# A fused attention and MLP block on 8 cores: the order of two token tiles between attention and inner layer, and the order of spills and weight loads

## The chip, the cores and the metric

The kernel runs on the 8 cores of one Trainium2 chip, every core with the same program on its own share of the tokens. The time is device microseconds of the slowest core. Engines are named as the profile does: PE is TensorE, DVE is VectorE, ACT is ScalarE, POOL is GpSimd, SP is SyncE (which here only issues DMAs).

## What is computed

A sandwich-norm block: attention with ALiBi slopes and a causal mask between two layer norms, then a gated MLP with integer weights between two layer norms, each added to its input.

```python
x = x + layernorm(attention(layernorm(x)))    # x: 4 x 512 x 1024, 32 heads of 32
x = x + layernorm(mlp(layernorm(x)))          # silu(x Wg * sg) * (x Wu * su), then Wd * sd; inner width 2752
layernorm(v) = (v - mean(v)) / sqrt(var(v) + 1e-5)
```

Arithmetic is in float32; the kernel gets that precision out of TensorE by splitting operands into a high and a low part and by summing two or three products.

## The kernel before, in words

Two cores share one of the 4 sequences. Each computes keys and values for all 512 positions (4 tiles of 128) and owns two tiles of queries (`OWN`, here slots 0 and 1, the "token tiles" 0 and 1 below).

**Attention.** Projections of queries and keys are made in 16 items (8 groups of 4 heads, for each a query item and a key item). The weights of an item are loaded by SP (`load_wqk`, ring of three raw tiles `w_raw`), split by POOL into `w_hi` and `w_lo` (`split_wqk`), and used by PE (`queries_keys`). ACT takes the product out of PSUM (`qk_f`), POOL splits it (`split_qk`, `qk_parts`), SP writes the two parts to DRAM (`spill`: one DMA for the high part, one for the low part, each behind its own wait) and reads them back in a layout by head (`gather`, into `q_stack` and `k_stack`). SP issues everything from one queue in program order. Ahead of the loop over the heads stand four turns (`PRE`), one item each; in the loop there is a turn every second head. A turn of SP is: `load_wqk(item + RING)`, `spill(item)`, then (in the loop, perhaps, a load of output weights) `gather(item)`. `load_wqk` waits until the matmuls of the item three before have ended. The first scores (line 561) wait for the stacks of group 0.

**Between attention and inner layer.** The output projection writes four PSUM banks, `o_bank[t][n]`, for token tile t and half n of the 1024 columns; `att_done` counts them. Then for each tile t:

- DVE: `attention_stats(t, h)` for both halves (line 1069), `attention_root(t)` (aggregate, `var_eps`, line 1075);
- POOL: the root `rstd` (line 1216, `inverse_roots`), then the mean of x1 (`mean_of_x1`, line 1313);
- DVE: `residual(t)`, two halves of x1 = x + rstd * attention (line 917), counted by `res_added`;
- ACT: a bias out of the mean (line 857), then a square with accumulation for each half (line 862), counted by `sq_done`;
- DVE: `second_root(t)` (line 1088), POOL: its root;
- DVE: `normalized(t)`, two halves of y (line 1098), counted by `y_ready[t]`;
- PE: eight transposes of y (line 605), ACT: high parts `yt_hi` (line 806), DVE: low parts `yt_lo` (line 923);
- POOL: x1 gets its shift added (`shift_of`, line 1223, and line 1326), which is needed only at the very end.

PE runs filler matmuls (`keep_warm`, line 613), 14 ahead of tile 0's transposes and 6 ahead of tile 1's; their result is not used. The gate/up matmuls (line 635) start when the high parts of tile 1's first half are there, since they take both tiles at once. Each engine runs its instructions in program order, so the order written out in `_(dve)` and `_(pool)` is the schedule.

**Inner layer.** 22 weight tiles (`load_hidden`): gate and up weights in `gu_raw`, down weights in `wd_raw`, a ring of six raw tiles. ACT makes high parts (`gu_high`, `wd_high`), DVE looks at each raw tile for its largest value (`look`, line 983), PE does gate/up for tile j and down for tile j - 2. The two weight tiles loaded first (`EARLY`) are split before the norm stage.

Of the kernel before, what the change touches and what calls it, by code (L numbers as in the profile page):

```python
# [9 lines left out]
ALU, ACT, AX = mybir.AluOpType, mybir.ActivationFunctionType, mybir.AxisListType  # L10
# [11 lines left out]
SLOTS = len(OWN)  # L22
# [6 lines left out]
N = 512  # L29
OH = DIM // N  # L30
# [19 lines left out]
EARLY = 2  # L50
RAW, GU_RING, WD_RING, H_RING = 6, 4, 8, 8
LAG, LATE = 2, 8
KEEP_WARM = (14, 6)
EPS = 1e-5
SCALE = HD ** -0.5
EXACT = 1 << 12
# [3 lines left out]
FIRST_NORM = TT  # L60
# [24 lines left out]
def build(nc, x, mask_in, k_rows, q_rows, w_qk, w_v, b_qk, b_v, w_out, b_out,  # L85
# [6 lines left out]
    with ctx:  # L92
# [13 lines left out]
        def sem(name):  # L106
            return ctx.enter_context(nc.semaphore(name))
# [10 lines left out]
        rstd = sb("rstd", [P, STATS], F32)  # L118
# [3 lines left out]
        x1_mean = sb("x1_mean", [P, SLOTS], F32)  # L122
# [49 lines left out]
        x1 = [sb(f"x1_{t}", [P, DIM], F32, at=qk_at + 4 * KB * t) for t in range(SLOTS)]  # L172
# [6 lines left out]
        res = [sb(f"res{t}", [P, DIM], F32, at=stack_at + 4 * KB * t) for t in range(SLOTS)]  # L179
# [5 lines left out]
        yt_hi = sb("yt_hi", [P, KC, QW], F32R, at=probs_at)  # L185
        yt_lo = sb("yt_lo", [P, KC, QW], F32R, at=probs_at + 8 * KB)
# [14 lines left out]
        o_bank = [[bank[7], bank[0]], [bank[1], bank[2]]]  # L201
        gu_bank = bank[3:7]
        y_banks = [bank[5:7], [bank[7], bank[0]]]
# [31 lines left out]
        att_done, res_added = sem("att_done"), sem("res_added")  # L235
# [3 lines left out]
        y_ready = [sem(f"y_ready{t}") for t in range(SLOTS)]  # L239
        y_tr, yt_hi_ready, yt_lo_ready = sem("y_tr"), sem("yt_hi_ready"), sem("yt_lo_ready")  # L240
# [34 lines left out]
        def _(sp):  # L275
            def load_wqk(n):

                wait(sp, qk_done, n - RING + 1)
                sp.dma_start(w_raw[n % RING][:], w_qk[n // 2, n % 2]).then_inc(w_loaded[n % RING], 16)
# [6 lines left out]
            def spill(item):  # L286


                g, s = divmod(item, 2)
                b = g % 2  # L290

                wait(sp, stacked[s][b], STACK[s] * (g // 2))
                sp.wait_ge(qk_hi_ready[s], g + 1)
                sp.dma_start(qk_dram[s][b][:, 0, :], qk_parts[s][:, 0, :].bitcast(F32)).then_inc(hi_spilled[s][b], 16)
                sp.wait_ge(qk_lo_ready[s], g + 1)
                sp.dma_start(qk_dram[s][b][:, 1, :], qk_parts[s][:, 1, :].bitcast(F32)).then_inc(lo_spilled[s][b], 16)
# [36 lines left out]
            for b in range(2):  # L333
                sp.dma_start(k_stack[b][3 * HD:3 * HD + 2, :, :].rearrange("p h t -> p (h t)").bitcast(F32),
                             k_rows_dram).then_inc(rows_k, 16)
            for item in range(PRE):
                load_wqk(item + RING)
                spill(item)
                gather(item)

            for m in range(HEADS):

                item = (m + QK_LEAD) // ITEM_STEPS - 1
                turn = m > 0 and m % ITEM_STEPS == 0 and item < 2 * GROUPS
                if turn:
                    if item + RING < 2 * GROUPS:
                        load_wqk(item + RING)
                    spill(item)
                c = m - WO_FIRST
                if 0 <= c < KC:  # L350

                    sp.wait_ge(v_done, 2 * TT)
                    sp.dma_start(wo_raw[:, c, :], w_out[c]).then_inc(wo_loaded[c], 16)
                if turn:
                    gather(item)
                if m == VHEADS + 2:

                    sp.wait_ge(av_done, VHEADS)
                    sp.dma_start(bo_row[:], b_out).then_inc(bo_loaded, 16)
# [521 lines left out]
        def _(dve):  # L881
# [32 lines left out]
            def scale_add(dst, src, norm, other):  # L914

                n = norm % STATS
                return nc.vector.scalar_tensor_tensor(dst, src, rstd[:, n:n + 1], other, ALU.mult, ALU.add)

            def low_half(banks, hi, lo, t, k, ready, done):
                dve.wait_ge(ready, 2 * t + k + 1)  # L920
                at = (slice(None), slice(4 * k, 4 * k + 4), slice(t * P, (t + 1) * P))
                src = banks[k][:].rearrange("p (c t) -> p c t", c=4)
                nc.vector.tensor_tensor(lo[at], src, hi[at].bitcast(F32), ALU.subtract).then_inc(done, 1)

            def low_rows(banks, hi, lo, t, ready, done):
                for k in range(2):
                    low_half(banks, hi, lo, t, k, ready, done)
# [91 lines left out]
            for m in range(LAST):  # L1019
# [15 lines left out]
                if 0 <= m - 3 < HEADS:  # L1035

                    n = m - 3
# [10 lines left out]
                for i in range(SLOTS):  # L1048
                    if 0 <= m - 1 < HEADS:
                        n = m - 1  # L1050
                        dve.wait_ge(pt_hi_ready, SLOTS * n + i + 1)
                        at = (slice(None), slice(PT_START[i], PT_START[i] + WIDTH[i] // P), slice(None))
# [14 lines left out]
            def attention_stats(t, h):  # L1067
                dve.wait_ge(att_done, OH * t + h + 1)
                return nc.vector.bn_stats(bn[:, (FIRST_NORM + t) % STATS, h, :], o_bank[t][h][:])

            def attention_root(t, ins):
                n = (FIRST_NORM + t) % STATS
                link(ins)
                link(nc.vector.bn_aggr(mean_var[:, n, :], bn[:, n].rearrange("p a s -> p (a s)")))
                nc.vector.tensor_scalar(var_eps[:, n:n + 1], mean_var[:, n, 1:2], EPS, None, ALU.add).then_inc(var_ready, 1)

            def residual(t):
                dve.wait_ge(rstd_ready, FIRST_NORM + t + 1)
                dve.wait_ge(res_loaded[t], 16)
                for n in range(OH):  # L1080
                    at = slice(n * N, (n + 1) * N)
                    scale_add(x1[t][:, at], o_bank[t][n][:], FIRST_NORM + t, res[t][:, at]).then_inc(res_added, 1)

            def second_root(t):

                n = (SECOND_NORM + t) % STATS
                dve.wait_ge(sq_done, OH * (t + 1))
                nc.vector.scalar_tensor_tensor(var_eps[:, n:n + 1], sq_sum[:, t, 0:1], EPS, sq_sum[:, t, 1:2],
                                               ALU.add, ALU.add).then_inc(var_ready, 1)

            def normalized(t):
                n = (SECOND_NORM + t) % STATS
                dve.wait_ge(rstd_ready, SECOND_NORM + t + 1)
                dve.wait_ge(x1_mean_ready, t + 1)
                dve.wait_ge(res_added, OH * (t + 1))
                for h in range(OH):
                    at = slice(h * N, (h + 1) * N)
                    nc.vector.tensor_scalar(res[t][:, at], x1[t][:, at], x1_mean[:, t:t + 1], rstd[:, n:n + 1],
                                            ALU.subtract, ALU.mult).then_inc(y_ready[t], 1)

            attention_stats(0, 0)
            attention_root(0, attention_stats(0, 1))
            attention_stats(1, 0)
            residual(0)
            attention_root(1, attention_stats(1, 1))
            second_root(0)
            residual(1)
            normalized(0)
            second_root(1)
            low_half(y_banks[0], yt_hi, yt_lo, 0, 0, yt_hi_ready, yt_lo_ready)  # L1110
            normalized(1)
            low_half(y_banks[0], yt_hi, yt_lo, 0, 1, yt_hi_ready, yt_lo_ready)
            low_rows(y_banks[1], yt_hi, yt_lo, 1, yt_hi_ready, yt_lo_ready)
            norms[0] = OUT_NORM
            for j in range(EARLY):
                for w in range(3):
# [92 lines left out]
        def _(pool):  # L1209
            norms = [0]  # L1210

            def inverse_roots(count):
                for _ in range(count):
                    n = norms[0] % STATS
                    pool.wait_ge(var_ready, norms[0] + 1)
                    nc.gpsimd.tensor_tensor(rstd[:, n:n + 1], var_eps[:, n:n + 1], neg_half[:], ALU.pow).then_inc(rstd_ready, 1)  # L1216
                    norms[0] += 1
# [53 lines left out]
            for m in range(LAST):  # L1271
                g, hh = divmod(m, HPG)
                item = (m + QK_LEAD) // ITEM_STEPS - 1
# [34 lines left out]
            def mean_of_x1(t):  # L1308

                n = (FIRST_NORM + t) % STATS  # L1310
                pool.wait_ge(rstd_ready, FIRST_NORM + t + 1)
                pool.wait_ge(x_mean_ready, t + 1)
                nc.gpsimd.tensor_scalar(x1_mean[:, t:t + 1], mean_var[:, n, 0:1], rstd[:, n:n + 1], x_mean[:, t:t + 1],
                                        ALU.mult, ALU.add).then_inc(x1_mean_ready, 1)

            inverse_roots(1)
            mean_of_x1(0)
            inverse_roots(2)
            mean_of_x1(1)
            inverse_roots(1)  # L1320
            for t in range(SLOTS):

                shift_of(FIRST_NORM + t, 0, t).then_inc(x1_shift_ready, 1)
                pool.wait_ge(x1_shift_ready, t + 1)
                pool.wait_ge(y_ready[t], OH)
                nc.gpsimd.tensor_scalar(x1[t][:], x1[t][:], shift[:, 0, t:t + 1], 1.0, ALU.add, ALU.mult).then_inc(x1_ready, 1)
            finish(0)
            pool.wait_ge(w_peak_ready, 1)
# [66 lines left out]
```

## Time and profile before

| | |
|---|---|
| Time, median of 3 runs | 360.13 us (359.92 to 360.81) |
| The profiled execution | 359.31 us, span of its slowest core 357.5 us (core 0; all cores 356.3 to 357.5) |
| PE busy | 331.9 us, 93% of the span |
| DVE, ACT, POOL busy | 247.5 us (69%), 212.2 us (59%), 133.1 us (37%) |
| PE, 40 slices in tenths | `1799999999999999999979997899999999999991` |
| Chain that ended last | PE 75%, DVE 9%, DMA 4%, ACT 4%, issue 3%, POOL 3% |
| Largest line of the chain | PE line 635 (gate/up) 23%, then line 464 (projections) 15% |

The slices are equal parts of the span; a digit is the busy share of PE in tenths, and 9 means 90% or more. The 7 and 8 in the middle (slices 25 and 26, 214 to 232 us) are where attention ends and the norm stage runs. The chain goes back from the last instruction to what released each step. The busy share is an average; the gaps themselves are read from the timelines and waits. A timeline row gives start, duration, engine, line, operation, output<-input, and in brackets the idle time before it with its releaser; rows of one kind in a row are merged (x2 with the whole duration).

### The profile page before, as it was taken

Reading aid. Unit: us, or ns where it says so; the run is one execution under the profiler, and the core shown is the slowest. Engines: PE = TensorE matmul, PEld = TensorE weight load, DVE = VectorE, ACT = ScalarE, POOL = GpSimd, SP = SyncE. Lnnn points to the kernel's source line nnn. Section 1 sums busy time; section 2 is a strip of 40 time slices with the busy share of each in tenths; the row PEclk is TensorE's granted clock in tenths of the full one; section 3 lists DMA queues with packets and bytes.
Section 4 is the critical chain, followed back from the end, with each engine's and each line's share of the span. In section 5 each row is a group of like instructions: output and inputs, shape, how many; then the busy total and the mean of one; then the engine's idle time right before and its main releaser. Section 6 shows DMA issues by size and latency. Waiting matters only on the chain.

```text
span 357.5 us, 6092 instructions; the slowest of 8 cores (356.3 to 357.5 us)
## 1 busy us (share of the span) xinstructions
PE 331.9 (93%) x2116; PEld 294.6 (82%) x2116; DVE 247.5 (69%) x457; ACT 212.2 (59%) x369; POOL 133.1 (37%) x117
## 2 busy tenths in 40 slices
PE   1799999999999999999979997899999999999991
PEld 1578888888898888898868876799999999999980
DVE  4496144546566656868787868899977686778655
ACT  1532153556465657677889866748867566576322
POOL 0659369735366552759868402300000000000002
PEclk9999999999999999999999999999999999999997
DMA  6993386577354353768789143999999998830003
GB/s 190 317 309 134 121 214 158 159 250 206 94 151 144 137 160 105 203 226 202 242 220 334 59 169 112 295 317 344 335 346 341 361 323 279 297 124 2 0 3 122
DMA packets 25276, 72.43 MB, mean 203 GB/s; under 512 B 3429, under 2 KB 8693, under 8 KB 22550
## 3 DMA queue, kind: packets, MB, share of 16 engines
q1 hardware_dynamic: 25242, 71.99, 63.7%
q8 instruction: 19, 0.31, 0.4%
q14 instruction: 15, 0.12, 0.1%
HBM read 64.64 MB, written 7.42 MB: 202 GB/s over the span
## 4 chain that ended last, share of the span: by engine, by line
PE 75%; DVE 9%; DMA 4%; ACT 4%; issue 3%; POOL 3%; SPq 0%; DVEq 0%; ACTq 0%; POOLq 0%
PE bank L635 23%; PE bank L464 15%; PE bank L672 10%; PE bank L440 9%; PE bank L588 6%; PE bank L569 5%; PE bank L511 4%; PE bank L561 3%; POOL wv_lo L1236 2%; DMA k_stack<-qk_dram 2%; DVE probs L1028 2%; ACT pt_hi L777 1%; DMA qk_dram<-qk_parts 1%; DVE o_lo L1016 1%; DVE bn L896 1%
## 5 line engine op out<-in xcount | busy, mean ns | idle before, releaser
L1216 POOL TENSOR_TENSOR rstd<-var_eps,neg_half 128x1 f32<-128x1 f32 x10 | 5.5, 550 | 148.2 <-DVE var_eps L899 131.9
L1053 DVE TENSOR_TENSOR pt_lo<-bank,pt_hi 128x256 fp32r<-128x256 f32 x64 | 35.5, 558 | 25.2 <-ACT pt_hi L777 23.9
L983 DVE TENSOR_REDUCE w_max<-gu_raw 128x1 f32<-128x1024 int32 (+1 forms) x44 | 52.2, 1190 | 0.0
L635 PE MATMUL bank<-yt_hi,gu_hi 128*128 128x256 f32 x344 | 48.2, 283 | 0.3 <-ACT yt_hi L806 0.3
L635 PE MATMUL bank<-yt_lo,gu_hi 128*128 128x256 f32 x344 | 48.3, 283 | 0.0
L635 PEld LDWEIGHTS bank<-yt_hi,gu_hi 128*128 128x128 f32 x344 | 45.5, 191 | 2.1 <-issue 0.5
L794 ACT ACTIVATE gu_hi<-gu_raw 128x1024 fp32r<-128x1024 int32 (+1 forms) x44 | 45.0, 1030 | 1.9 <-DMA gu_raw<-in_w_gu 1.2
L1028 DVE CUSTOM_DVE_ANT_0 probs<-bank,mask 128x256 f32<-128x256 f32 x64 | 33.0, 553 | 18.7 <-PE bank L561 18.6
L635 PEld LDWEIGHTS bank<-yt_lo,gu_hi 128*128 128x128 f32 x344 | 44.3, 192 | 0.0
L770 ACT ACTIVATE probs<-probs,neg_max 128x256 f32<-128x256 f32 x64 | 37.4, 610 | 8.7 <-DVE neg_max L1028 7.4
L1243 POOL TENSOR_TENSOR w_lo<-w_raw,w_hi 128x1024 fp32r<-128x1024 f32 x16 | 38.5, 2409 | 1.3
L672 PE MATMUL bank<-wd_hi,h_hi 128*128 128x512 f32 x88 | 33.8, 391 | 0.0
L672 PE MATMUL bank<-wd_hi,h_lo 128*128 128x512 f32 x84 | 33.0, 392 | 0.0
L777 ACT ACTIVATE pt_hi<-bank 128x256 fp32r<-128x256 f32 x64 | 29.3, 486 | 5.9 <-PE bank L569 4.7
L588 PE MATMUL bank<-pt_hi,v_st 128*96 128x128 f32 (+1 forms) x128 | 27.9, 259 | 3.0 <-DVE o_t L1043 3.0
L758 ACT ACTIVATE av_lo<-bank 32x256 f32<-32x256 f32 x32 | 12.0, 375 | 27.5 <-PE bank L588 27.0
L818 ACT ACTIVATE silu_g<-bank,scale_gu 128x256 f32<-128x256 f32 (+1 forms) x22 | 10.4, 472 | 29.7 <-PE bank L635 29.7
L569 PE MATMUL bank<-ident,probs 128*128 128x128 f32 x192 | 27.1, 273 | 0.9 <-DVE pt_lo L1053 0.9
L464 PE MATMUL bank<-xt_hi,w_lo 128*128 128x512 f32 (+1 forms) x128 | 27.9, 345 | 0.0
L464 PE MATMUL bank<-xt_hi,w_hi 128*128 128x512 f32 (+1 forms) x128 | 27.8, 344 | 0.0
L464 PE MATMUL bank<-xt_lo,w_hi 128*128 128x512 f32 (+1 forms) x128 | 26.9, 337 | 0.0
L983 DVE TENSOR_REDUCE w_max<-wd_raw 128x1 f32<-128x1024 int32 x22 | 26.8, 1217 | 0.0
(108 smaller groups left out, 685.4 us busy)
## 6 DMA issues: line engine op xcount, KB each, us to landing
gu_raw<-in_w_gu SPq DMA_DIRECT2D x21, 1024.0 KB, 11.3
wd_raw<-in_w_down SPq DMA_DIRECT2D x22, 512.0 KB, 12.6
w_raw<-in_w_qk SPq DMA_DIRECT2D x16, 512.0 KB, 4.9
k_stack<-qk_dram SPq DMA_DIRECT2D x24, 256.0 KB, 5.7
wv_raw<-in_w_v SPq DMA_DIRECT2D x8, 512.0 KB, 12.4
qk_dram<-qk_parts SPq DMA_DIRECT2D x16, 256.0 KB, 2.4
wo_raw<-in_w_out SPq DMA_DIRECT2D x8, 512.0 KB, 5.7
q_stack<-qk_dram SPq DMA_DIRECT2D x24, 128.0 KB
```

Source lines behind the costliest of these rows:

```text
L464: mm = nc.tensor.matmul(dst, ws[:, c, :], src, start=(r == 0), stop=(r == PASSES * KC - 1))
L569: tr = nc.tensor.transpose(tr_bank[i][:, j * P:(j + 1) * P], probs[(m - 1) % 2][:, START[i] + j * P:START[i] + (j + 1) * P], ident[:])
L588: mm = nc.tensor.matmul(av_bank[0:3 * HD, slots[0] * P:QW].rearrange("p (t q) -> p t q", q=P), v_st[half][:, kb, hv // 2, parts, :].rearra ...
L635: mm = nc.tensor.matmul(dst, ws[:, w if whole else 0, c, :], ys[:, c, :], start=(k == 0 and c == 0 and (whole or w == 0)), stop=(k == (2 i ...
L672: mm = nc.tensor.matmul(o_bank[t][n][:], hs[:, t * P:(t + 1) * P], ws[:, n * N:(n + 1) * N], start=(j == 0 and k == 0), stop=(ends and k = ...
L770: nc.scalar.activation(pr, pr, ACT.Exp, bias=neg_max[:, m % 2, i:i + 1], scale=-1.0).then_inc(exp_done, 1)
L777: nc.scalar.activation(pt_hi[n % 2][:, PT_START[i]:PT_START[i] + WIDTH[i] // P, :], tr_bank[i][:, 0:WIDTH[i]].rearrange("p (j q) -> p j q" ...
L794: nc.scalar.activation(gu_hi[j % GU_RING][at], gu_raw[n][at], ACT.Copy).then_inc(gu_hi_ready, 1)
L983: nc.vector.tensor_reduce(w_max[:, 3 * j + w:3 * j + w + 1], src, AX.XY if w < 2 else AX.X, ALU.max, apply_absolute_value=True).then_inc(s ...
L1028: nc.vector.tensor_tensor_reduce(out=probs[m % 2][:, at], in0=s_bank[i][:, 0:WIDTH[i]], in1=mask[:, at], scale=1.0, scalar=3e38, op0=ALU.a ...
L1053: nc.vector.tensor_tensor(pt_lo[n % 2][at], tr_bank[i][:, 0:WIDTH[i]].rearrange("p (j q) -> p j q", q=P), pt_hi[n % 2][at].bitcast(F32), A ...
L1243: nc.gpsimd.tensor_tensor(w_lo[n][:], w_raw[n][:], w_hi[n][:].bitcast(F32), ALU.subtract).then_inc(w_lo_ready[n], 1)
```

## The change

It has three parts.

1. In SP's queue, `spill(item)` is issued ahead of `load_wqk(item + RING)`, in the four turns ahead of the loop and in the turns of the loop.
2. In DVE's order, `residual` and `normalized` are split by halves. The second half of tile 0's residual moves behind tile 1's root; both halves of tile 1's residual move ahead of tile 0's second root; the second root of tile 1 moves between the halves of tile 0's normalization; all low parts move behind tile 1's normalization. In POOL's order the mean of tile 1 is computed ahead of the second root of tile 0, and the wait for y of both tiles moves ahead of the shifts of x1.
3. The filler matmuls are 18 and 2 instead of 14 and 6.

```diff
-KEEP_WARM = (14, 6)
+KEEP_WARM = (18, 2)
...
             for item in range(PRE):
+                spill(item)
                 load_wqk(item + RING)
-                spill(item)
                 gather(item)
...
                 if turn:
+                    spill(item)
                     if item + RING < 2 * GROUPS:
                         load_wqk(item + RING)
-                    spill(item)
...
-            def residual(t):
+            def residual(t, n):
                 dve.wait_ge(rstd_ready, FIRST_NORM + t + 1)
                 dve.wait_ge(res_loaded[t], 16)
-                for n in range(OH):
-                    at = slice(n * N, (n + 1) * N)
-                    scale_add(x1[t][:, at], o_bank[t][n][:], FIRST_NORM + t, res[t][:, at]).then_inc(res_added, 1)
+                at = slice(n * N, (n + 1) * N)
+                scale_add(x1[t][:, at], o_bank[t][n][:], FIRST_NORM + t, res[t][:, at]).then_inc(res_added, 1)
...
-            def normalized(t):
+            def normalized(t, h):
...
             attention_stats(1, 0)
-            residual(0)
+            residual(0, 0)
             attention_root(1, attention_stats(1, 1))
+            residual(0, 1)
+            for h in range(OH):
+                residual(1, h)
             second_root(0)
-            residual(1)
-            normalized(0)
+            normalized(0, 0)
             second_root(1)
-            low_half(y_banks[0], yt_hi, yt_lo, 0, 0, yt_hi_ready, yt_lo_ready)
-            normalized(1)
-            low_half(y_banks[0], yt_hi, yt_lo, 0, 1, yt_hi_ready, yt_lo_ready)
-            low_rows(y_banks[1], yt_hi, yt_lo, 1, yt_hi_ready, yt_lo_ready)
+            normalized(0, 1)
+            for h in range(OH):
+                normalized(1, h)
+            for t in range(SLOTS):
+                low_rows(y_banks[t], yt_hi, yt_lo, t, yt_hi_ready, yt_lo_ready)
...
-            inverse_roots(1)
-            mean_of_x1(0)
-            inverse_roots(2)
-            mean_of_x1(1)
-            inverse_roots(1)
+            for t in range(SLOTS):
+                inverse_roots(1)
+                mean_of_x1(t)
+            inverse_roots(SLOTS)
+            for t in range(SLOTS):
+                pool.wait_ge(y_ready[t], OH)
             for t in range(SLOTS):
 
                 shift_of(FIRST_NORM + t, 0, t).then_inc(x1_shift_ready, 1)
                 pool.wait_ge(x1_shift_ready, t + 1)
-                pool.wait_ge(y_ready[t], OH)
```

## Rows read from the trace of the kernel before

**Rows 1.** Timeline of PE on core 0, norm stage.

```profile
217.86 3.33 PE L613 MATMUL bank<-o_hi 128*128 128x512 f32 x14
223.10 1.07 PE L605 MATMUL bank<-ident,res 128*128 128x128 f32 x8 [1.91 <-DVE res L1098]
223.93 1.64 PE L613 MATMUL bank<-o_hi 128*128 128x512 f32 x6
226.41 1.06 PE L605 MATMUL bank<-ident,res 128*128 128x128 f32 x8 [0.84 <-DVE res L1098]
227.82 2.15 PE L635 MATMUL bank<-yt_hi,gu_hi 128*128 128x256 f32 x16 [0.34 <-ACT yt_hi L806]
```

**Rows 2.** Timeline of DVE on core 0, norm stage.

```profile
217.99 1.40 DVE L917 SCALAR_TENSOR_TENSOR x<-bank,rstd,res 128x512 f32<-128x512 f32 x2
219.30 0.69 DVE L1069 BATCH_NORM_STATS2 bn<-bank 128x6 f32<-128x512 f32 x1
...
220.27 0.15 DVE L1075 TENSOR_SCALAR var_eps<-mean_var 128x1 f32<-128x1 f32 x1
...
221.09 1.41 DVE L917 SCALAR_TENSOR_TENSOR x<-bank,rstd,res 128x512 f32<-128x512 f32 x2 [0.56 <-POOL rstd L1216]
222.42 0.99 DVE L1098 TENSOR_SCALAR res<-x,x_mean,rstd 128x512 f32<-128x512 f32 x2
...
225.01 1.71 DVE L1098 TENSOR_SCALAR res<-x,x_mean,rstd 128x512 f32<-128x512 f32 x2
...
227.70 1.29 DVE L923 TENSOR_TENSOR yt_lo<-bank,yt_hi 128x512 fp32r<-128x512 f32 x2 [0.39 <-ACT yt_hi L806]
```

**Rows 3.** Timeline of POOL on core 0, norm stage.

```profile
220.51 1.06 POOL L1216 TENSOR_TENSOR rstd<-var_eps,neg_half 128x1 f32<-128x1 f32 x2 [2.43 <-DVE var_eps L1075]
...
224.87 1.11 POOL L1326 TENSOR_SCALAR x<-x,shift 128x1024 f32<-128x1024 f32 x1
...
226.88 1.12 POOL L1326 TENSOR_SCALAR x<-x,shift 128x1024 f32<-128x1024 f32 x1 [0.50 <-DVE res L1098]
```

**Rows 4.** Timeline of ACT on core 0, norm stage.

```profile
218.82 0.72 ACT L862 ACTIVATE res<-x,sq_bias 128x512 f32<-128x512 f32 x1 [0.51 <-DVE x L917]
...
221.94 0.20 ACT L857 ACTIVATE sq_bias<-x_mean 128x1 f32<-128x1 f32 x1 [1.59 <-POOL x_mean L1313]
...
223.51 0.19 ACT L862 ACTIVATION_READ_ACCUMULATOR res<-x,sq_bias 128x1 f32 x1
```

**Rows 5.** View of all cores: span and mean granted clock.

```profile
core 6: 357.4 us, clock 0.994
```

**Rows 6.** Timeline of SP's queue on core 0, ahead of the loop.

```profile
43.21 0.43 SPq L279 DMA_DIRECT2D w_raw<-in_w_qk  x1
```

**Rows 7.** Chain that ended last, in order of time: start, duration, what.

```profile
44.21 4.44 DMA qk_dram<-qk_parts
...
49.51 7.16 DMA k_stack<-qk_dram
```

**Rows 8.** Timeline of PE on core 0, the first scores.

```profile
56.80 0.59 PE L561 MATMUL bank<-k_stack,q_stack 98*128 98x256 f32 x2 [0.28 <-DMA k_stack<-qk_dram]
```

**Rows 9.** Page, part 6: DMA issues, KB each, median us to landing.

```profile
w_raw<-in_w_qk SPq DMA_DIRECT2D x16, 512.0 KB, 4.9
...
qk_dram<-qk_parts SPq DMA_DIRECT2D x16, 256.0 KB, 2.4
```

**Rows 10.** Timeline of POOL on core 0, ahead of the loop.

```profile
54.35 2.02 POOL L1241 TENSOR_SCALAR w_hi<-w_raw 128x1024 fp32r<-128x1024 f32 x1
```

**Rows 11.** Timeline of ACT on core 0, inner layer.

```profile
259.26 1.06 ACT L794 ACTIVATE gu_hi<-gu_raw 128x1024 fp32r<-128x1024 int32 x1 [0.91 <-DMA gu_raw<-in_w_gu]
```

**Rows 12.** Timeline of PE on core 0, inner layer.

```profile
258.27 1.11 PE L635 MATMUL bank<-yt_hi,gu_hi 128*128 128x256 f32 x8
```

**Rows 13.** Stretches of core 1: busy PE, PEld, DVE, ACT, POOL, then PEclk, DMA, GB/s.

```profile
222.30:225.71 3.41, 3.41 (x13) 3.02 (x13) 2.27 (x6) 1.62 (x4) 2.32 (x4) 0.50 1.06 356
```

**Rows 14.** Timeline of PE on core 1, norm stage.

```profile
222.13 1.80 PE L605 MATMUL bank<-ident,res 128*128 128x128 f32 x8 [1.91 <-DVE res L1098]
```

More of the change, by code:

```diff
@@ L1095, in normalized @@
                 dve.wait_ge(res_added, OH * (t + 1))
[L1096 to L1099, printed above, removed]
+                at = slice(h * N, (h + 1) * N)
+                nc.vector.tensor_scalar(res[t][:, at], x1[t][:, at], x1_mean[:, t:t + 1], rstd[:, n:n + 1],
+                                        ALU.subtract, ALU.mult).then_inc(y_ready[t], 1)
             attention_stats(0, 0)
```

## The prediction

> **What bounds the kernel now.** I read the waits of TensorE first, then its timeline, then those of VectorE, GpSimd and ScalarE in one stretch, then the queue of SyncE. TensorE is busy nearly the whole span, so only what shortens a gap of TensorE can shorten the kernel. Two gaps touch the change. The large one lies between attention and the inner layer [rows 1]: after the last output projection TensorE runs 14 filler matmuls from 217.86, idles 1.91 us until the transposes of token tile 0 at 223.10, runs 6 fillers from 223.93, idles 0.84 us, transposes tile 1 at 226.41, and starts the gate/up matmuls at 227.82. So 9.96 us pass, of which the fillers compute nothing. The other gap is 0.28 us at 56.80 on core 0, where the first scores wait for the gather into k_stack [rows 8].
>
> Why is tile 1 late? On VectorE [rows 2], var_eps of tile 1's first norm is ready from 220.27. Behind it stand the residuals of tile 1 at 221.09, the normalization of tile 0 at 222.42 (two halves in 0.99 us) and that of tile 1 at 225.01 (two halves in 1.71 us). ScalarE squares tile 1 only after GpSimd has given its mean: bias at 221.94, last accumulator read from 223.51 to 223.70 [rows 4]. GpSimd runs two roots back to back from 220.51, so tile 1's mean waits behind tile 0's second root, and at 224.87 it starts the shift of x1, 1.11 us long, right before VectorE's normalization of tile 1 [rows 3]. The 0.72 us by which 1.71 exceeds 0.99 is time in which two engines work on SBUF at once.
>
> **The change in the norm stage.** I replay each engine's new order with the old spacings, on core 0's clock.
>
> VectorE keeps 217.99 for the first half of tile 0's residual, then takes one half (a half every 0.67: 221.09 to 222.42 is two of them [rows 2]) and goes on to tile 1's last statistics at 218.66 instead of 219.30. Statistics to var_eps take 0.97 [rows 2], so var_eps comes at 219.63, 0.64 earlier. GpSimd's root follows after 0.24 (220.27 to 220.51) and VectorE's use of it 0.58 after the root's start (220.51 to 221.09) [rows 2, 3]. So: the second half of tile 0's residual at 219.74, tile 1's residuals at 220.45 and 221.12, tile 0's second var_eps at 221.79. That last step is later than now, since tile 1 goes first.
>
> ScalarE starts a square 0.83 after the residual that it reads (217.99 to 218.82) [rows 2, 4]. Tile 0's second square, now waiting on the moved half, starts at 220.57 and lasts 0.72; tile 1's bias follows at 221.30, and bias to last read takes 1.76 (221.94 to 223.70) [rows 4]: 223.06, 0.64 earlier.
>
> Tile 0's second root starts at 222.03, its normalization at 222.61, 0.19 later than now. Tile 1's second var_eps follows at 223.09 and its root would start at 223.33. The other half of tile 0's normalization is issued at about 223.20, one short step behind, and would end at 223.74. With the root unhindered, tile 1's normalization starts at 223.91.
>
> TensorE: 18 fillers from 217.86 end at 222.10 (14 last 3.33, so about 0.23 more for each) [rows 1]. A first transpose starts 0.68 after its normalization (222.42 to 223.10) [rows 1, 2]: 223.29. The second four start at about 223.88, since that half is now apart, and take 0.41. Two fillers from 224.29 end their issue at 224.75, so tile 1's transposes start at 224.75; its data is there at 224.59. From there to the gate/up matmuls it is 1.41 (226.41 to 227.82) [rows 1]: 226.16, a gain of 1.66. The four fillers that are moved cost nothing where they go, because 222.10 is 1.19 before the transposes; the four taken away would otherwise have ended after tile 1's data is there.
>
> **The one unseen cost** is GpSimd's root beside VectorE's half normalization, which starts first. No row has that pair. The nearest row is the stretched 225.01: an operation that met one of the other engine took 0.72 longer [rows 2, 3]. Bounds: no delay (gain 1.66), or the root waits until 223.74, 0.41 late. Then the data of tile 1 is there at 225.00, 0.25 after the fillers: gain 1.41. I take the middle of the delay, 0.28, since a stretched operation overlaps partly, and get 1.55. A delay on the low side changes nothing, since the fillers end at 224.75 anyway.
>
> In "SBUF — State Buffer", section "Who interferes with whom", the Trainium skill says that such an operation of VectorE and one of GpSimd exclude each other for a whole instruction, whichever issues first. By that rule the gain would be the low end, 1.41; the trace agrees for the stretched normalization at 225.01.
>
> The contention at 225.01 itself goes: GpSimd's wait for both tiles' y_ready now stands ahead of both shifts of x1. The shifts then lie beside VectorE's low parts and beside the looks at the weights, and only the final sums need x1. A shift started at 226.88 already lies beside low parts at 227.70, two of which take 1.29 [rows 2, 3], 0.65 each: so I cost it at nothing, at most the 0.72 of above once, where tile 0's low parts have some 2 us before TensorE reads them. The low parts of tile 0 go behind tile 1's normalization, start about 224.9, and end with those of tile 1 as bound by ScalarE, so they too shift by the gain. Whatever follows on VectorE and ScalarE follows TensorE.
>
> **The change in SyncE's order.** Each of the 13 loads of projection weights that follow the first three now stands behind its turn's two spills. Before, the weights of group 0's turn were issued at 43.21 [rows 6] and the spill behind them at 44.21; it took 4.44 to land [rows 7], where the median is 2.4 [rows 9]. Its landing released the gather, whose last piece took 7.16 [rows 7]. Freed of the weights the gather goes out up to 2 us earlier, but then the weights stand before it in the queue. On core 0 that can give 0 to 0.28 us, the wait at 56.80 [rows 8]. Core 6 has a span of 357.4 [rows 5] against core 0's 357.5, and I found no such wait there, so only the difference of the spans, some 0.13, shows in the slowest core. I take 0.13. The weights themselves: GpSimd splits that item at 54.35 [rows 10], 11.1 after the old issue, and they take 4.9 to land [rows 9], so their issue could move by 6 us unseen; it moves by the time to the end of the low spill, which its own landing chain puts under 3. In the loop over the heads a load is split one turn, that is two heads, after its issue. I cost these at nothing; without the cover the price is the lateness itself, on the first projection matmul of that item.
>
> **Sum.** 1.55 + 0.13 = 1.68 us. The profiled execution took 359.31 with a span of 357.5, so 357.63. The median of the runs is 0.82 above it: 360.13 - 1.68 = 358.45.
>
> **Rivals.**
> 1. Slower: the gather behind the weights. If the spill lands no sooner than now (because the gather of the queries holds the queue, not the weights), then the weights start behind it and the gather waits for the whole load: +4.9 [rows 9], as core 0 has no slack at 56.80. 360.13 - 1.55 + 4.9 = 363.5. It decides once the gather lands 1.55 later, and is over the bound from 2.6 on. Against it: the median spill of 2.4. Chance 0.05.
> 2. The supply of the inner layer gives the gain back: weights arrive at times of their own, and ScalarE waited 0.91 us for a tile at 259.26 [rows 11]. If TensorE caught up with it, the end stays: 360.1. Against: that wait is for tile 9, and TensorE is then in tile 6 (258.27) [rows 12]; three tiles of slack. Chance 0.06.
> 3. The clock. On core 1 the granted clock was 0.50, the 1.2 GHz level, from 222.30 to 225.71 [rows 13], after its idle time there, and eight transposes took 1.80 [rows 14] against 1.07 on core 0 [rows 1]. If such a stretch fell on the first gate/up matmuls with its full length of 3.41, half of it is lost: 1.7, and 360.13 - 1.68 + 1.7 = 360.15. Against: the longest idle time shrinks from 1.91 to 1.2, and the second from 0.84 to under 0.3. Chance 0.04.
> 4. Tile 0's chain, made later, ends last (more waits in VectorE's queue than replayed): tile 0 at 222.6 has 1.5 us before tile 1's data; it would have to lose all of it. About 359.6. Chance 0.04.
>
> **How the numbers follow.** The forecast, 358.45 (gain 1.1 to 2.4), has 0.81. Within 0.3% is 1.08 us, about what a measurement of this kernel can tell from no change. Forecast alone: 357.7 to 359.0, from a gain of 1.41 alone up to 1.94 with the whole 0.28, and 0.45 more on either side for the spread of the runs before (359.92 to 360.81). The range reaches 357.5 to 359.4, to take in part of rival 4. Faster 0.81 (the forecast), within 0.3% 0.14 (rivals 2 to 4), slower 0.05 (rival 1).
>
> **What would show it.** In the changed kernel: fillers to gate/up matmuls 8.3 to 8.6 us instead of 9.96; the idle time before tile 0's transposes near 1.2; var_eps of tile 1 0.64 earlier; two halves of tile 1's normalization in 1.0 instead of 1.7; a root beside a half normalization longer than 0.55, or the normalization behind it late, by 0 to 0.4; no wait for k_stack at the first scores. Wrong would be a wait for k_stack that grew, a wait of TensorE for gu_hi or h_lo, or a granted clock of 0.50 on most cores after 226.

## The result, and the profile after

| | before | after |
|---|---|---|
| Median of 4 runs each | 360.31 us (359.92 to 360.81) | 358.21 us (357.76 to 358.55) |
| Ratio after / before | | 0.9951 [0.9936, 0.9966] |
| The profiled execution | 359.31 us, span 357.5 | 358.55 us, span 356.8 (core 1) |
| First filler to first gate/up matmul | 9.96 us (core 0), 10.5 (core 1) | 8.33 us (all 8 cores) |
| First gate/up to last matmul | 122.11 to 122.12 us | 122.11 to 122.12 us |
| PE busy | 331.9 us, 93% | 332.8 us, 93% |
| Waits of ScalarE for gu_raw, by core | 0 to 2.8 us | 0 to 8.6 us |

The kernel is faster by 0.49%, 1.77 us at 360.31, with 1.2 to 2.3 us as the interval; the two medians themselves differ by 2.10. The kernel before stands at 360.31 here and at 360.13 in the prediction because a fourth run has joined its three. The forecast was 358.45 in a range of 357.5 to 359.4. The row of the fillers, called the stage below, is where the time went: 9.96 - 8.33 = 1.63 us leave the norm stage on core 0. The row under it says that the inner layer gives none of it back.

The page of after (core 1), parts 1, 2 and 5: engines, slices, and the group of ScalarE that splits the gate/up weights.

```profile
PE 332.8 (93%) x2116; PEld 295.5 (83%) x2116; DVE 246.7 (69%) x457; ACT 213.0 (60%) x369; POOL 133.2 (37%) x117
...
PE   2799999999999999999978999899999999999991
...
L794 ACT ACTIVATE gu_hi<-gu_raw 128x1024 fp32r<-128x1024 int32 (+1 forms) x44 | 45.2, 1035 | 8.7 <-DMA gu_raw<-in_w_gu 8.6
```

The slices tell almost nothing of so small a change: slice 25 is a 9 where it was a 7, slice 22 an 8 where it was a 9, and the two pages are of different cores. ScalarE's wait for gu_raw, up to 2.8 us on a core before and now up to 8.6, looks alarming, yet TensorE has no wait for gu_hi on that core: it is idle time of an engine that does not set the end.

The view of all cores of after, span and mean granted clock:

```profile
core 0: 355.1 us, clock 0.997
core 1: 356.8 us, clock 0.988
```

The slowest span shrinks by 0.7 us only, 357.5 to 356.8, and not by the 1.63 of the stage, because it is another core. Core 1 starts its fillers at 218.78, 0.92 later than core 0 before ([rows 1], 217.86). It lost time ahead of the stage: its granted clock was 0.50 from 16.9 us on for 3.41 us, which core 0 before had not, and it idled 0.92 us ahead of the scores of the last group. So the spans of two slowest cores can't be subtracted here; the stage has to be read by itself.

Now the norm stage. Timeline of PE of after on core 0, the answer to [rows 1]:

```profile
217.27 4.24 PE L613 MATMUL bank<-o_hi 128*128 128x512 f32 x18
222.68 1.09 PE L605 MATMUL bank<-ident,res 128*128 128x128 f32 x8 [1.17 <-DVE res L1096]
223.53 0.71 PE L613 MATMUL bank<-o_hi 128*128 128x512 f32 x2
224.20 1.06 PE L605 MATMUL bank<-ident,res 128*128 128x128 f32 x8
225.60 2.15 PE L635 MATMUL bank<-yt_hi,gu_hi 128*128 128x256 f32 x16 [0.34 <-ACT yt_hi L806]
```

The idle time ahead of tile 0 is 1.17 (it was 1.91), and the one ahead of tile 1 (0.84) is gone: its transposes follow the two fillers without a bracket. VectorE on the same core, the answer to [rows 2]:

```profile
219.02 0.15 DVE L1075 TENSOR_SCALAR var_eps<-mean_var 128x1 f32<-128x1 f32 x1
219.10 2.15 DVE L917 SCALAR_TENSOR_TENSOR x<-bank,rstd,res 128x512 f32<-128x512 f32 x3
221.17 0.15 DVE L1087 SCALAR_TENSOR_TENSOR var_eps<-sq_sum 128x1 f32<-128x1 f32 x1
221.99 0.55 DVE L1096 TENSOR_SCALAR res<-x,x_mean,rstd 128x512 f32<-128x512 f32 x1 [0.67 <-POOL rstd L1217]
...
222.52 0.54 DVE L1096 TENSOR_SCALAR res<-x,x_mean,rstd 128x512 f32<-128x512 f32 x1
223.50 1.00 DVE L1096 TENSOR_SCALAR res<-x,x_mean,rstd 128x512 f32<-128x512 f32 x2 [0.44 <-POOL rstd L1217]
224.42 2.48 DVE L923 TENSOR_TENSOR yt_lo<-bank,yt_hi 128x512 fp32r<-128x512 f32 x4
```

Tile 1's normalization takes 1.00 for its two halves where it took 1.71, and stands 1.51 after tile 0's (221.99 to 223.50), where it stood 2.59 after it (222.42 to 225.01). GpSimd, the answer to [rows 3]:

```profile
219.26 0.55 POOL L1217 TENSOR_TENSOR rstd<-var_eps,neg_half 128x1 f32<-128x1 f32 x1 [1.76 <-DVE var_eps L1075]
...
222.69 0.78 POOL L1217 TENSOR_TENSOR rstd<-var_eps,neg_half 128x1 f32<-128x1 f32 x1 [0.73 <-DVE var_eps L1087]
```

The third root lies beside the half normalization of 222.52 and takes 0.78 instead of 0.55. All eight cores show 0.78.

SyncE's queue of after on core 0, the answer to [rows 6, 7]: the spill of group 0, then the weights, then the gather.

```profile
44.14 0.34 SPq L294 DMA_DIRECT2D qk_dram<-qk_parts  x1
45.51 0.34 SPq L296 DMA_DIRECT2D qk_dram<-qk_parts  x1
45.90 0.43 SPq L279 DMA_DIRECT2D w_raw<-in_w_qk  x1
46.74 1.90 SPq L310 DMA_DIRECT2D k_stack<-qk_dram  x3
```

The gather is issued at 46.74 (48.66 before), 1.9 sooner, because its spill landed sooner. But it now stands behind the weights. Page of after, part 6 (core 1), against [rows 9] (core 0):

```profile
w_raw<-in_w_qk SPq DMA_DIRECT2D x16, 512.0 KB, 5.9
k_stack<-qk_dram SPq DMA_DIRECT2D x24, 256.0 KB, 7.3
...
qk_dram<-qk_parts SPq DMA_DIRECT2D x16, 256.0 KB, 3.0
```

The wait at the first scores is gone on core 0 and stands on core 2 instead, larger than the 0.28 of [rows 8]. The PE timeline of core 2:

```profile
57.51 0.58 PE L561 MATMUL bank<-k_stack,q_stack 98*128 98x256 f32 x2 [0.81 <-DMA k_stack<-qk_dram]
```

### The profile page after: what moved, and what is told of

The parts are those of the page before. It is cut to its first block, busy times and chain, and to the rows that moved or that the text cites. A ratio compares the mean times of both kernels' runs of the same rounds, so it can differ in the third digit from the quotient of the medians.

```text
span 356.8 us, 6095 instructions; the slowest of 8 cores (354.5 to 356.8 us)
## 1 busy us (share of the span) xinstructions
PE 332.8 (93%) x2116; PEld 295.5 (83%) x2116; DVE 246.7 (69%) x457; ACT 213.0 (60%) x369; POOL 133.2 (37%) x117
## 4 chain that ended last, share of the span: by engine, by line
PE 76%; DVE 8%; issue 7%; ACT 3%; DMA 3%; POOL 1%; SPq 1%; DVEq 0%; ACTq 0%; POOLq 0%
PE bank L635 23%; PE bank L464 17%; PE bank L440 12%; PE bank L672 10%; PE bank L588 5%; PE bank L569 4%; DMA wv_raw<-in_w_v 3%; PE bank L561 3%; DVE probs L1028 2%; ACT pt_hi L777 2%; DVE o_lo L1016 1%; PE bank L511 1%; DVE o_t L1043 1%; PE bank L473 1%; ACT probs L770 1%
## 5 line engine op out<-in xcount | busy, mean ns | idle before, releaser
L588 PE MATMUL bank<-pt_lo,v_st 128*96 128x128 f32 (+1 forms) x128 | 26.6, 265 | 0.0
```

What stands on the lines that cost most here:

```text
L588: mm = nc.tensor.matmul(av_bank[0:3 * HD, slots[0] * P:QW].rearrange("p (t q) -> p t q", q=P), v_st[half][:, kb, hv // 2, parts, :].rearra ...
```

## Experiments

The theory was: the gain is the norm stage alone, part of it from the order (tile 1's chain sooner), part from the shifts that no longer meet a normalization, part from the fillers moved ahead; SyncE's order is worth about nothing. Rivals: the queue's order carries some of it; the fillers do; the clock does. Each ratio is against the kernel before on the same chip, with its 95% interval.

**One part alone: SyncE's order.** Before, with both pieces of the diff in SyncE's program.

```diff
+                spill(item)
                 load_wqk(item + RING)
-                spill(item)
```

> The kernel before with part 1 of the change alone (each spill ahead of the weights' load). Theory A (the order of the queue is worth nothing, because the weights now stand ahead of the gather): within 0.3 us of before on the median; the last piece of the first gather into k_stack lands about as late, or up to 1 us later, seen from the first projection matmul; the wait for it ahead of the first scores is between 0 and 1 us, on other cores than now. Theory B (the spill's earlier landing is the second source of the gain): 0.3 to 0.5 us faster and no core waits for k_stack. The norm stage stays at 9.95 us in both.

Measured: 360.03 us, ratio 0.9991 [0.9975, 1.0007]. No core waits for the first k_stack. The stage is 9.96 on four cores and 10.5 on the other four, where the granted clock fell. The order in the queue is worth nothing that can be measured; the interval has room for up to 0.9 us, so it can't tell the forecast's 0.13 from nothing.

**The other part alone: the norm stage.** The changed kernel with SyncE's old order. And the changed kernel once more, beside it.

```diff
+                load_wqk(item + RING)
                 spill(item)
-                load_wqk(item + RING)
```

> The kernel before with the new order of VectorE and GpSimd and the 18 and 2 fillers, SyncE's queue as before. Theory A: the whole gain, 1.6 us (358.7 against 360.3), norm stage 8.33 us on every core. Theory B: 0.3 to 0.5 us less than the full change gives.

> The full change once more, on the same chip as its two halves. Theory A: equal to the norm half within 0.3 us, 1.6 to 1.8 us faster than before. Theory B: 2.0 us faster, and ahead of the norm half by 0.3 to 0.5. The norm stage is 8.33 us in both; how much the rest of the span differs from core to core tells how much of the median is spread.

Measured: 358.49, ratio 0.9951 [0.9938, 0.9963], for the norm stage alone; 358.1, ratio 0.9950 [0.9937, 0.9963], for both. The stage is 8.32 to 8.34 on all 16 cores. With the norm stage alone two cores wait for the first k_stack (0.65 and 0.24), with both parts none. So the norm stage by itself gives all the gain that the intervals, some 0.5 us to either side, can show.

**The fillers alone.** Before, with four fillers moved ahead of tile 0's transposes.

```diff
-KEEP_WARM = (14, 6)
+KEEP_WARM = (18, 2)
```

> The kernel before with 18 and 2 fillers alone. In the old order tile 1's transposes wait for VectorE, so the two fillers end early (near 224.6 instead of 225.6 on core 0's clock) and the idle time ahead of the transposes grows from 0.84 to 1.75 us, while that ahead of tile 0's falls from 1.91 to 1.0. Theory A: no change in time, stage 9.95 us, at most the core on which the clock fell is spared. Rival: the fillers themselves held tile 1's transposes, then the stage falls by up to 0.9 us.

Measured: 361.18, ratio 1.0022 [1.0008, 1.0036]: slower. The stage is 9.96 as before, but look at PE on core 1:

```profile
218.38 4.24 PE L613 MATMUL bank<-o_hi 128*128 128x512 f32 x18
223.62 1.06 PE L605 MATMUL bank<-ident,res 128*128 128x128 f32 x8 [1.00 <-DVE res L1098]
224.44 0.71 PE L613 MATMUL bank<-o_hi 128*128 128x512 f32 x2
226.94 1.06 PE L605 MATMUL bank<-ident,res 128*128 128x128 f32 x8 [1.78 <-DVE res L1098]
228.34 3.40 PE L635 MATMUL bank<-yt_hi,gu_hi 128*128 128x256 f32 x16 [0.34 <-ACT yt_hi L806]
```

Sixteen gate/up matmuls take 3.40 where [rows 1] have 2.15. The stretch that shows it on that core (busy time of PE, PEld, DVE, ACT, POOL, then PEclk, DMA share, GB/s):

```profile
228.76:232.17 3.41, 3.41 (x18) 3.41 (x17) 3.41 (x5) 2.76 (x3) 0.00 (x0) 0.50 1.00 297
```

With only two fillers between the tiles and the old order, the idle time ahead of tile 1 is 1.78 instead of 0.84, and the granted clock then is 0.50, the 1.2 GHz level, for 3.41 us, over work that sets the end. That happened on five of the eight cores; from the first gate/up to the last matmul they take 123.61 instead of 122.12: 1.49 us lost.

**The order alone.** The new order of VectorE and GpSimd with the old fillers, (14, 6), and SyncE's old order (edit: all hunks of the diff but KEEP_WARM and SyncE's).

> The new order of VectorE and GpSimd with the old fillers, 14 and 6, SyncE's queue as before. Theory A: the six fillers behind tile 0's transposes hold TensorE until about 0.9 us after tile 1's data is there (four more at 0.23), so the stage is 9.2 us, a gain of 0.7 of the 1.63; idle time ahead of tile 0's transposes 2.1 us, and the granted clock falls on some cores, which costs these another 0.5 to 1.5. Rival: the stage is 8.33 as with 18 and 2, the fillers do not matter.

Measured: 360.14, ratio 0.9995 [0.9973, 1.0016]: no change. PE on core 0, which kept its clock:

```profile
216.26 3.33 PE L613 MATMUL bank<-o_hi 128*128 128x512 f32 x14
221.67 1.09 PE L605 MATMUL bank<-ident,res 128*128 128x128 f32 x8 [2.07 <-DVE res L1096]
222.52 1.63 PE L613 MATMUL bank<-o_hi 128*128 128x512 f32 x6
223.98 1.03 PE L605 MATMUL bank<-ident,res 128*128 128x128 f32 x8
225.36 2.14 PE L635 MATMUL bank<-yt_hi,gu_hi 128*128 128x256 f32 x16 [0.34 <-ACT yt_hi L806]
```

The stage is 9.10 here: the order works, and six fillers now end after tile 1's data. But the idle time ahead of tile 0 is 2.07, and three cores lost the clock. PE of core 2, and its stretches in a fence of their own:

```profile
223.23 1.81 PE L605 MATMUL bank<-ident,res 128*128 128x128 f32 x8 [2.07 <-DVE res L1096]
224.70 2.60 PE L613 MATMUL bank<-o_hi 128*128 128x512 f32 x6
```

```profile
223.38:226.79 3.41, 3.41 (x13) 3.03 (x13) 2.52 (x5) 1.19 (x2) 2.11 (x4) 0.50 1.05 296
```

The stage takes 10.3 to 10.7 on those three cores, no less than the 10.5 of a core that lost the clock in the kernel before. Cores 2 and 7 are also the slowest of the kernel (358.1 and 358.6), and the slowest core is the time. So the order's 0.85 on five cores does not show at all.

**The shifts alone.** Before, with GpSimd waiting for both tiles' y_ready ahead of both shifts.

```diff
             for t in range(SLOTS):
+                pool.wait_ge(y_ready[t], OH)
+            for t in range(SLOTS):
```

> The kernel before with GpSimd's wait for y of both tiles put ahead of the shifts of x1, nothing else. Theory A: the two halves of tile 1's normalization take 1.0 instead of 1.71 us, tile 1's transposes start at the end of the fillers or 0.7 earlier, the stage is 9.2 to 9.3 instead of 9.95. Then the reorder proper is worth the other 0.9. Rival: the 1.71 is not from GpSimd, the stage stays at 9.95.

Measured: 360.15, ratio 1.0008 [0.9985, 1.0031]; stage 9.23 on six cores, 10.5 on cores 2 and 3, again with the clock at 0.50. Timeline of VectorE on core 0:

```profile
222.55 0.99 DVE L1098 TENSOR_SCALAR res<-x,x_mean,rstd 128x512 f32<-128x512 f32 x2
...
225.13 1.00 DVE L1098 TENSOR_SCALAR res<-x,x_mean,rstd 128x512 f32<-128x512 f32 x2
```

With no shift beside it tile 1's normalization takes 1.00 and the stage is 9.96 - 9.23 = 0.73 shorter, the whole of 1.71 - 0.99 = 0.72 within a hundredth. That the 0.72 came from the shift beside it is shown, and that it lay on the path too. The time does not follow, because the two cores that lost the clock gain nothing: 10.5 here and 10.5 in the kernel before.

**Fewer fillers ahead.** The changed kernel with (14, 2).

```diff
-KEEP_WARM = (18, 2)
+KEEP_WARM = (14, 2)
```

> The full change with 14 and 2 fillers: four fewer ahead of tile 0's transposes. Theory A: the stage stays at 8.33 us, since those four end 1.2 us before the transposes, but the idle time becomes 2.1 us and the granted clock falls on some cores, during the transposes or over the first gate/up matmuls; each such core loses 0.5 to 1.5 us and the slowest core makes the time 1 us longer than the full change. Rival: the clock holds and the time equals the full change.

Measured: 358.71, ratio 0.9957 [0.9940, 0.9975]. The stage is 8.33 on five cores, so the four fillers add nothing to it. On cores 2, 3 and 5 it is 9.4 to 9.7. PE on core 2, then its stretch:

```profile
222.95 1.52 PE L605 MATMUL bank<-ident,res 128*128 128x128 f32 x8 [2.08 <-DVE res L1096]
224.12 1.20 PE L613 MATMUL bank<-o_hi 128*128 128x512 f32 x2
225.12 1.89 PE L605 MATMUL bank<-ident,res 128*128 128x128 f32 x8
```

```profile
223.45:226.87 3.42, 3.42 (x16) 2.87 (x14) 2.23 (x5) 1.79 (x3) 2.02 (x5) 0.50 0.97 278
```

What the four fillers ahead buy is the clock. In the medians it is not told apart (the intervals of 0.9957 and 0.9950 overlap); in the traces it is, three cores of eight against none. Beside the order alone, 0.9995, this kernel differs by four fewer fillers between the tiles (and by SyncE's order, which measured nothing), and it has nearly the whole gain. So what the new order needs first is that those four go.

**The root without a neighbour.** The changed kernel, with VectorE waiting for tile 1's second root ahead of the second half of tile 0's normalization.

```diff
             normalized(0, 0)
             second_root(1)
+            dve.wait_ge(rstd_ready, SECOND_NORM + SLOTS)
             normalized(0, 1)
```

> The full change with one more wait: the second half of tile 0's normalization waits until tile 1's second root is done, so that VectorE's operation and GpSimd's root no longer lie beside each other. Theory A (the root of 0.78 us was held by that operation): the root takes 0.55 us. The half that waited then delays tile 1's normalization by its own step, so tile 1's data is there 0.2 us later than in the full change and the stage is 8.5 us. Rival (this root is longer for another reason): it stays at 0.78, and the stage is 8.7.

Measured: 359.99, ratio 0.9985 [0.9967, 1.0004]. GpSimd, then PE, on core 1:

```profile
221.89 0.55 POOL L1218 TENSOR_TENSOR rstd<-var_eps,neg_half 128x1 f32<-128x1 f32 x1 [0.73 <-DVE var_eps L1087]
```

```profile
221.89 0.63 PE L605 MATMUL bank<-ident,res 128*128 128x128 f32 x4 [1.17 <-DVE res L1096]
223.08 0.66 PE L605 MATMUL bank<-ident,res 128*128 128x128 f32 x4 [0.56 <-DVE res L1096]
223.49 0.71 PE L613 MATMUL bank<-o_hi 128*128 128x512 f32 x2
224.04 1.04 PE L605 MATMUL bank<-ident,res 128*128 128x128 f32 x8
```

The root is back at 0.55, so the neighbour had cost it 0.23. The stage was expected at 8.5 and is 8.93: I had left out that the two fillers are queued behind the last four transposes of tile 0. These now wait 0.56 more, and the fillers, no longer tile 1's data, end last. Two cores also lost the clock. Undoing a contention of 0.23 by a wait cost 0.6.

**Where the queue's cover ends.** The changed kernel with each turn's gather, too, ahead of its load of projection weights (and of the output weights, which stand behind).

```diff
                 spill(item)
+                gather(item)
                 load_wqk(item + RING)
-                gather(item)
```

> The full change, but in SyncE's queue each turn is spill, gather, then the weights' load (and in the loop the output weights' load behind it too). Theory A: with nothing ahead of it the last piece of the first gather lands about 2 us sooner, seen from the first projection matmul, than with the weights ahead of it (21 to 21.5 on average, needed at 22.1), and no core waits for k_stack, first or last group; the time is equal to the full change or up to 0.3 us better. Rival: the gather's own traffic sets its landing, no change. A wait of TensorE for weights would show that the loads now come too late.

Measured: 363.03, ratio 1.0077 [1.0044, 1.0109]: slower by 2.8 us. The first gather does land sooner, 20.1 us after the first projection matmul on the mean of the cores, and no core waits for it. But on core 4 the weights of group 0's turn go out at 48.83, 5.6 after [rows 6]. GpSimd there, and PE in the next fence:

```profile
57.56 1.04 POOL L1241 TENSOR_SCALAR w_hi<-w_raw 128x1024 fp32r<-128x1024 f32 x1 [3.03 <-DMA w_raw<-in_w_qk]
```

```profile
58.75 0.95 PE L463 MATMUL bank<-xt_hi,w_hi 128*128 128x256 f32 x6 [1.86 <-POOL w_hi L1241]
```

**The gather ahead of the output weights only.** The changed kernel with one line of SyncE's loop moved.

```diff
                         load_wqk(item + RING)
+                if turn:
+                    gather(item)
```

(The same two lines go from behind the load of the output weights; the spill stands ahead of the weights as in the changed kernel.)

> The full change, and in the loop the gather is issued ahead of the output weights' load. Theory A: the last gather into k_stack lands some 1 us sooner (186 to 191 us with the load ahead of it, needed near 190), so the wait of up to 0.9 us before the scores of the last group goes; the median gains 0 to 0.3 us. Rival: SyncE's wait for the spill's landing keeps the output weights back, TensorE or ScalarE waits for wo_hi or wo_lo, and the time is up to 1 us longer.

Measured: 359.64, ratio 0.9973 [0.9950, 0.9995], no more than the changed kernel gains. The last gather lands no sooner (184.8 to 192.7 over the cores, 186.2 to 191.3 in the changed kernel), and four cores idle ahead of the last scores, 0.43, 0.87, 0.93 and 2.34 us. On the last of them, core 1, the granted clock then falls to 0.50 for 3.41 us from 194.1 on. What sets that landing stays open. No version was measured faster than the change.

## Why the prediction was right, and where not

**The norm stage** (predicted 1.55, between 1.41 and 1.66): 1.63 measured, 8.33 on every core against 9.96 on the seven that kept their clock, and the steps of the replay are met. Shifted by the 0.59 by which core 0 starts its fillers sooner (217.27 against 217.86), var_eps of tile 1 was predicted at 219.04 and stands at 219.02; the idle time ahead of tile 0 at 1.19, and is 1.17; the second halves and the low parts cost nothing, as worked out. Putting each engine's new order to the old spacings was enough, because no spacing that mattered changed but one.

**The unseen pair** (root beside half normalization, delay 0 to 0.41, taken 0.28): 0.23. Even that did not reach TensorE: tile 1's data is there at 223.50 + 0.68 = 224.18, and the fillers end at 224.20. So the gain is near the upper bound. The 1.55 was low by a slip of its own: 0.28 is the middle of 0.16 to 0.41, the part that can be seen behind the fillers, not of the whole delay, whose middle of 0.21 would have given 1.61. The Trainium skill's rule ("SBUF — State Buffer", "Who interferes with whom"), by which the whole instruction excludes the other, gave 0.41 and a gain of 1.41. The 0.78 of the root bears out that they hinder each other, but by less than their overlap: 0.37 of VectorE's half (222.69 to 223.06) lay beside it, and it lost 0.23. The prediction's remark that the trace agrees at 225.01 is to be read in the same way: the shift ran until 225.98, 0.97 beside that normalization, which lost 0.72.

**The queue of SyncE** (0.13): this step failed, though too small to move the forecast. No gain shows (0.9991 [0.9975, 1.0007], and 0.9950 against 0.9951). I had booked the wait of one core as gone; it went there and came back larger on another, the sign that I had named for being wrong. What I left at nothing is what the weights cost the gather behind them. Over all profiled executions, 40 cores with the old order and 48 with the new one (the kernel with the gather first left out), counted from the first projection matmul:

| first gather into k_stack, mean over the cores | old order | new order |
|---|---|---|
| Spill of the high part, issue to landing | 4.1 us | 2.6 us |
| Gather issued | 14.1 | 12.6 |
| Issue to last landing | 6.7 | 8.6 |
| Last piece landed | 20.8 (18.6 to 23.7) | 21.2 (20.1 to 23.0) |
| Cores that wait for it | 9 (0.24 to 1.54) | 2 (0.81 and 0.26) |

The spill releases the gather 1.4 sooner, and the weights ahead of it take that and 0.4 more. This is rival 1 in the small, well under the 1.55 from which it would have taken the gain away. The wait became rarer all the same, because the landings scatter less, and the scores ask for the data at 22.1: the latest landings come sooner, the early ones later, which costs nothing. The last group pays in turn: with the new order 3 of 40 cores idle ahead of its scores (0.43 to 0.92, one of them the slowest core of the changed kernel), with the old one 1 of 40 (0.31); these 40 leave out the kernel that moves that gather too. The median time shows none of it. "Their issue could move by 6 us unseen" was wrong as well: with the issue at 48.83, 5.6 after [rows 6], GpSimd waited 3.03. The 4.9 that I took for the load is the median over all 16; this one, issued behind a gather, released GpSimd only at 57.56, 8.7 later. The change moves it by 2.7 (43.21 to 45.90), and that is covered.

**Rival 2** (supply of the inner layer) did not occur: 122.11 to 122.12 in both, although ScalarE now waits up to 8.6 us for gu_raw.

**Rival 3** (the clock) was put on the wrong side. I priced it as a danger to the changed kernel. It is the stage before the change that loses it, and each of its parts changed alone: [rows 13] was not one core's bad luck but what this stage does on some cores. In the profiled executions cores at 0.50 in or right after the stage number:

| kernel | fillers, order | idle ahead of tile 0, tile 1 | cores at 0.50 |
|---|---|---|---|
| before | 14/6, old | 1.91, 0.84 | 1 of 8 |
| spill order alone | 14/6, old | as before | 4 of 8 |
| shifts late | 14/6, old | 1.91, none | 2 of 8 |
| order alone | 14/6, new | 2.07, none | 3 of 8 |
| fewer fillers | 14/2, new | 2.08, none | 3 of 8 |
| fillers alone | 18/2, old | 1.00, 1.78 | 5 of 8 |
| root alone | 18/2, new, with a wait | 1.17, and 0.56 amid tile 0 | 2 of 8 |
| the change, again, norm stage alone, gather first, gather before output weights | 18/2, new | 1.17, none | 0 of 40 |

What a lost clock costs depends on the gap behind it. In the kernel before, tile 1's idle time of 0.84 takes up part of it, and the core loses 0.55 us (10.5 against 9.96). Where that gap is closed the price is 1.2 (root alone), 1.3 (shifts late), 1.4 (fewer fillers) and 1.5 to 1.6 us (order alone), the first gate/up matmuls counted in. So shortening the stage and leaving the clock at risk gives a core that loses it little or nothing.

So neither half works by itself: the order without the fillers 0.9995, the fillers without the order 1.0022, both 0.9951. My sum had the four fillers taken away on the path and the four put ahead as free. Both hold for the stage, 8.33 with 14/2 as with 18/2; left out was what they do to the clock. The order opens the idle time ahead of tile 0 from 1.91 to 2.07, and the four fillers close it to 1.17. How much of the 1.77 us is the clock and how much the 1.63 of the stage can't be split with medians: against the kernel before, a core that had kept its clock gains 1.63 and one that had lost it 0.55 more.

**Rival 4** (tile 0's chain last) did not occur: tile 0's transposes lie 1.52 ahead of tile 1's.

**The sum.** 1.68 was forecast and 1.77 [1.2, 2.3] measured. That they lie so close is in part luck: the stage was put 0.08 too low and the queue 0.13 too high, and the clock was in no term. The 359.0 of "forecast alone" is a slip too: a gain of 1.41 and 0.45 of spread come to 359.2, which the range covers.

## What to carry to other kernels

Replay each engine's new order with the old trace's spacings, and then read what keeps the other engines busy in each gap that the new order opens: a gap moved is also a clock put at risk, on whichever core is unlucky, and the slowest core is the time. A wait that one core of eight shows is not yet a gain when it goes; ask how many cores have it over several traces. Closing a gap behind such a place makes a lost clock dearer, since the gap no longer takes up part of it. Here the fillers belonged ahead of the longest remaining gap, and none more behind it than the data's wait has room for. An order and its fillers are tried together, since each alone measured nothing or worse.

## What the runs showed of the hardware that was not expected

- The granted clock's stretch at 0.50 was 3.41 or 3.42 us long each time that it was read in this stage, after idle times of 0.56 to 2.08 us. Which cores get it differs between kernels whose order in this stage is the same (1 and 4 of 8). It costs 1.49 us over gate/up matmuls, nearly half its length, 1.2 to 1.6 over transposes and fillers with no gap behind them, and 0.55 with a gap of 0.84 behind.
- A GpSimd operation on one column (128x1) beside a VectorE operation on 128x512 took 0.78 instead of 0.55; a 128x512 pair of normalizations beside a GpSimd operation on 128x1024 took 1.71 instead of 0.99. A small operation loses as well as a large one.
- The high part of a spill landed 1.5 us sooner (4.1 to 2.6 on the mean) with the weights' 512 KB issued behind it instead of ahead, and the gather that it releases took 1.8 longer (6.7 to 8.6) and landed 0.4 later. The queue's order moved the delay from one transfer to the next.
